# Two layers of a graph network on one core: who adds up q and k, what is prepared ahead, who clears the buffers, and the order of degrees, roots and the choice in the second layer

## The diff under test

In the first layer:

- DVE prepares two tiles ahead of the projections, and adds up q and k (`add_to_sums`, two additions of 125x512 for each tile from the second on), so PE's forty instructions of `add_sums` become four at the end. The loops on PE and DVE are written out.
- `attend` uses the banks ps_b and ps_c in turn, and waits for the tile before the last one.
- `prepare_ff` runs three tiles ahead.
- POOL keeps only the clearing of v_, of the first two tiles of k, and of b2. The rest of POOL's part goes to ACT as copies of zeros, 1024 columns each where there is room: nine behind tiles of attend, seven behind tiles of the feed-forward, and two for w1 and w2. DVE clears three of its four rows before its last tile.

In the nodes block:

- DVE's sum of counts is cut in two (two tiles, three tiles); the degrees of the first two tiles come behind product 0, those of the next three behind product 1 in a bank of their own.
- A_LAG is 5; the weighted degrees come behind product 9 instead of product 8.
- DVE makes the roots and `conv_spread` right behind the last tile, ahead of the logits and the choice. w_lin, b_lin and bo are loaded first and have a semaphore of their own (`lin_in`), so the product with w_lin waits for these and for `shifted_ready`, not for all ten loads.

```diff
@@ flow_attention, POOL
-            pool.wait_ge(s["d_out"], T + 1)
-            for part in (qkv[:, 0], qkv[:, 1, 2:], wo, mixed_w, kv_t, k_sum, q_sum):
-                nc.gpsimd.memset(part, 0.0).then_inc(s["cleared"], 1)
@@ DVE
+            def add_to_sums(t):
+                for name, of, total in (("q", q, q_sum), ("k", k, k_sum)):
+                    dve.wait_ge(s[name + "_ready"], t + 1)
...
+                    v.tensor_tensor(total[r, :], tile(of, 0) if t == 1 else total[r, :], tile(of, t),
+                                    ALU.add).then_inc(s[name + "_summed"], 1)
-            staggered(c, 4, prepare, add_biases, nothing)
+            prepare(0, 0)
+            prepare(1, 1)
+            for t in range(T):
+                if t + 2 < T:
+                    prepare(t + 2, t % 2)
+                if t >= 2:
+                    add_to_sums(t - 1)
+                add_bias("q", ps_a, q, t)
+                add_bias("k", ps_b, k, t)
+                if t == T - 1:
+                    add_to_sums(t)
+                add_bias("v", ps_c, v_, t)
...
-            prepare_ff(0, 0)
-            prepare_ff(1, 1)
-            for t in range(T):
-                if t + 2 < T:
-                    prepare_ff(t + 2, t % 2)
+            for t in range(3):
+                prepare_ff(t, t % 2)
+            for t in range(T):
+                if t + 3 < T:
+                    prepare_ff(t + 3, (t + 1) % 2)
@@ ACT
+            def clear(part):
+                n = part.shape[1] // D
+                nc.scalar.copy(part.rearrange("p (n d) -> p n d", n=n),
+                               positions.zeros[:].unsqueeze(1).broadcast_to([P, n, D])).then_inc(s["act_cleared"], 1)
...
+                if t < len(behind_mix):
+                    clear(behind_mix[t])
...
+                if t < len(behind_attend):
+                    clear(behind_attend[t])
@@ PE
-            staggered(b, 0, turn(s["in_ready"], s["turned_out"], work), project, add_sums)
+            turn_in(0, 0)
+            for t in range(T):
+                if t + 1 < T:
+                    turn_in(t + 1, (t + 1) % 2)
+                project(t, t % 2)
+            pe.wait_ge(s["q_summed"], T - 1)
+            pe.matmul(ps_q, ones, q_sum[0:NT, :], start=True, stop=True)
...
-                pe.wait_ge(s["d_out"], t + 1)
-                linear(ps_b, u, mixed_w).then_inc(s["d_done"], 1)
+                if t >= 2:
+                    pe.wait_ge(s["d_out"], t)
+                linear((ps_b, ps_c)[u], u, mixed_w).then_inc(s["d_done"], 1)
@@ nodes
-A_LAG = 4
+A_LAG = 5
+FIRST_T = 2
...
+            for n in (slice(0, FIRST_T * NT), slice(FIRST_T * NT, MID)):
+                v.reduce_sum(in_sum[r, 0, n], counts[r, :, n].rearrange("p b n -> p n b"), AX_X).then_inc(s["summed"], 1)
...
                 combine(t)
+            inverse_root()
+            dve.sem_inc(s["roots_ready"], 1)
...
+            v.tensor_scalar(conv_spread, g.ones[:], b_conv[:, 0:1], None, ALU.mult).then_inc(s["spread_ready"], 1)
...
-            inverse_root()
-            dve.sem_inc(s["roots_ready"], 1)
...
-            pe.wait_ge(s["qkv_in"], 16 * 10)
+            pe.wait_ge(s["lin_in"], 16 * 3)
             pe.wait_ge(s["spread_ready"], 1)
+            pe.wait_ge(s["shifted_ready"], 1)
```

More of the change, by code:

```diff
@@ L819, in _ @@
                     late_side(*part)
+                if t == 0:
+                    act.wait_ge(s["d_done"], T + 2)
+                if t < len(behind_attend):
+                    clear(behind_attend[t])
+            clear(w1.rearrange("p k n -> p (k n)"))
             act.wait_ge(s["f_done"], T + 2)
-            for part in (w1.rearrange("p k n -> p (k n)"), w2.rearrange("p k n -> p (k n)")):
-                for i in range(2):
-                    nc.scalar.copy(part[:, i * D:(i + 1) * D], positions.zeros[:]).then_inc(s["act_cleared"], 1)
-            act.wait_ge(s["act_cleared"], 4)
+            clear(w2.rearrange("p k n -> p (k n)"))
+            act.wait_ge(s["act_cleared"], len(behind_mix) + len(behind_attend) + 2)
         @block.tensor
@@ L1514, in _ @@
             c.link(v.tensor_scalar(top0[:], top0[:], total[:, 0:1], None, ALU.mult))
-            dve.wait_ge(s["tail_in"], 16 * 5)
-            c.link(v.reciprocal(temperature[:], temperature[:]))
-            dve.wait_ge(s["qkv_in"], 16 * 10)
-            v.tensor_scalar(conv_spread, g.ones[:], b_conv[:, 0:1], None, ALU.mult).then_inc(s["spread_ready"], 1)
-            c.link(v.tensor_tensor(b_lin, b_lin, bo, ALU.add))
             dve.wait_ge(s["row_done"], 1)
@@ L1522, in _ @@
             dve.wait_ge(s["row_ready"], 1)
+            dve.wait_ge(s["qkv_in"], 16 * 7)
             dve.wait_ge(s["fetched"], 16)
@@ L1790, in project @@
                         pe.wait_ge(s["row_ready"], 1)
+                    if not t and name == "q":
+                        pe.wait_ge(s["qkv_in"], 16 * 7)
                     for k in range(KD):
```

68 lines of the change are left out of this document (42 added, 26 removed).

## The computation

```python
edge_index = jnp.stack([src, dst])
deg = jnp.maximum(segment_sum(ones(dst.shape), dst, 1250), 1.0)
xn = _layernorm(x)
x = x + _L0_gnn_ref(xn, src, dst, deg, ...) + _L0_mix_ref(xn[None], ...)[0]
x = x + _L0_ffn_ref(_layernorm(x)[None], ...)[0]        # one expert of 16 for all nodes
xn = _layernorm(x)
x = x + _L1_gnn_ref(xn, edge_index, edge_weight, ...) + _L1_mix_ref(xn[None], ...)[0]
x = x + _L1_ffn_ref(_layernorm(x)[None], ...)[0]        # two experts of 8 for each node

# in _L0_mix_ref, flow attention over all nodes:
q = sigmoid(x @ Wq + bq); k = sigmoid(x @ Wk + bk); v = x @ Wv + bv
sink_incoming = 1.0 / einsum(q + EPS, k.sum(axis=2) + EPS)
source_outgoing = 1.0 / einsum(k + EPS, q.sum(axis=2) + EPS)
...
# in _L0_ffn_ref: one choice from the mean over all nodes
scores = softmax(mean(x, axis=1) @ Wg + bg); idx = argmax(scores)
y = gate * (x @ We[idx] + be[idx])
# in _L1_gnn_ref: weighted degrees with a loop at each node, and their inverse roots
dinv = where(deg > 0, rsqrt(deg), 0.0); norm = dinv[src] * w * dinv[dst]
```

## Where the time went without the edit

| | before |
|---|---|
| median of 3 runs | 1926.62 us (1926.17 to 1927.8) |
| profiled execution, its own time | 1927.84 us |
| its span | 1926.0 us |
| PE busy | 1701.5 us (88%) |
| DVE busy | 895.7 us (47%) |
| ACT busy | 542.1 us (28%) |
| POOL busy | 751.2 us (39%) |

### Its profile

The page is one execution under the profiler, slowest core; times in us unless marked ns, Lnnn a source line. Parts: engine busy times, 40 slices in busy tenths (PEclk is TensorE's granted clock), DMA queues, the critical chain, the costliest instruction groups (busy, mean ns, idle before and its releaser), DMA issues. The chain is left out here.

```text
span 1926.0 us, 26185 instructions
## 1 busy us (share of the span) xinstructions
PE 1701.5 (88%) x8051; PEld 1108.9 (58%) x8052; DVE 895.7 (47%) x2244; ACT 542.1 (28%) x1504; POOL 751.2 (39%) x866
## 2 busy tenths in 40 slices
PE   5589988987588888898699997799999999999998
PEld 4134434545477777544344455677677677677675
DVE  7932277345699999788566567100000000000002
ACT  0011101122488888401111134121121122122113
POOL 0577777777788888740111100400000000034005
PEclk9999989999799999999799998899999999999999
DMA  8000092000300000202200042756304400520003
GB/s 250 2 2 2 9 361 59 13 23 13 80 1 0 1 0 0 55 1 85 69 1 0 1 175 116 222 196 240 141 22 191 191 22 16 196 70 16 22 16 118
DMA packets 76225, 144.19 MB, mean 75 GB/s; under 512 B 21809, under 2 KB 23425, under 8 KB 71941
## 3 DMA queue, kind: packets, MB, share of 16 engines
q1 hardware_dynamic: 49415, 118.60, 17.4%
q0 software_dynamic: 18976, 10.95, 2.5%
q10 hardware_dynamic: 7776, 13.97, 2.2%
HBM read 107.75 MB, written 35.69 MB: 74 GB/s over the span
## 5 line engine op out<-in xcount | busy, mean ns | idle before, releaser
L338 POOL DMA_INDIRECT sorted_edges<-fa_records,fa_edge_slot x313 | 312.6, 999 | 155.3 <-issue 100.4
L2058 PEld LDWEIGHTS et_ps_h<-ex_turned,arena 128*128 128x128 f32 x3072 | 348.1, 193 | 21.5 <-issue 21.5
L2058 PE MATMUL et_ps_h<-ex_turned,arena 128*128 128x128 f32 x3072 | 348.4, 276 | 10.3 <-issue 10.3
L2068 PE MATMUL et_ps_y<-arena,et_hidden_t 128*128 x768 | 337.5, 592 | 0.0
L1968 DVE TENSOR_SCALAR ex_turned<-et_ps_t,ex_ln_g,ex_ln_b 128x128 f32<-128x128 f32 x96 | 32.8, 404 | 584.1 <-PE et_ps_t L2038 584.1
L2068 PEld LDWEIGHTS et_ps_y<-arena,et_hidden_t 128*128 128x128 f32 x768 | 142.2, 190 | 160.7 <-issue 160.7
L1054 POOL TENSOR_SCALAR ad_row<-iota,ad_edges 128x128 fp32r<-128x128 f32 x295 | 211.3, 728 | 40.3 <-PE ad_ps L1130 30.7
L1107 ACT ACTIVATE ad_row_high<-ad_row,ad_edges 128x128 fp32r<-128x128 f32 x472 | 184.2, 391 | 50.0 <-DVE ad_row L1076 34.7
L1129 PE MATMUL ad_ps<-ad_to,ad_row_high 128*128 128x320 f32 x472 | 153.0, 336 | 51.2 <-ACT ad_row_high L1107 48.2
L1939 POOL DMA_INDIRECT xn_rows<-slot_out,from_slots x10 | 12.2, 1217 | 475.6 <-POOLq L1936 472.8
L1074 DVE TENSOR_SCALAR ad_to<-iota,ad_edges 128x320 fp32r<-128x320 f32 x472 | 169.7, 419 | 9.8 <-DMA ad_edges<-sorted_edges 9.8
(11 more groups left out here) (399 smaller groups left out, 2155.0 us busy)
## 6 DMA issues: line engine op xcount, KB each, us to landing
arena<-L_ffn_W SPq DMA_DIRECT2D x16, 4096.0 KB, 18.4
slot_rows<-fa_zeros SPq DMA_DIRECT2D x1, 7424.0 KB, 28.0
slot_out<-fa_zeros SPq DMA_DIRECT2D x1, 7168.0 KB, 50.0
slot_out<-et_y ACTq DMA_DIRECT2D x24, 256.0 KB, 2.0
et_rows_in<-slot_rows ACTq DMA_DIRECT2D x24, 256.0 KB, 2.7
sorted_edges<-fa_records,fa_edge_slot POOLq DMA_INDIRECT x313
arena<-x SPq DMA_DIRECT2D x1, 2240.0 KB
neighbour<-fa_Wv SPq DMA_DIRECT2D x10, 224.0 KB
```

The lines of the kernel that those rows point to most:

```text
L338: nc.gpsimd.indirect_dma_start(g.sorted_edges, bass.IndirectOffsetOnAxis(ap=self.edge_slot[0:rows, e:e + 1], axis=0), self.records[0:rows, ...
L2058: last = pe.matmul(ps_h[:, f % 2, i, :], x.weights[:, at:at + P], turned[:, k, :], start=(k == 0), stop=(k == KD - 1))
L2068: last = pe.matmul(ps_y[:], hidden_t[:, i, :], x.weights[:, bass.ds(buffer * (2 * HALF) + (HALF + i * D), D)], start=(i == 0), stop=(i == ...
```

## On the chip

The edit saved 1.3% of the run time.

The changed kernel takes 1903.06 us (median of 4 runs, 1898.52 to 1904.98), the kernel before 1926.66 (4 runs, 1926.17 to 1927.8): a ratio of 0.9873, 95% interval 0.9854 to 0.9892, 23.6 us faster. The sum was 23.6, the time forecast 1903.0. The agreement is partly luck: the blocks give 12.5 us for the first layer, 5.6 for the degrees and 4.3 for the roots, where the sum had 11.4, 7.4 and 4.8, and 1.2 us of the measured difference belong to no part.

A forecast was written before the change was run, and what follows sets the result against it. POOL's scatters with clearing behind them were taken to bound flow attention, DVE the nodes block's tile loop, one chain its tail. First layer 11.4 (13.0 - 1.6), degrees 7.4, roots 4.8: 1926.6 - 23.6 = 1903.0 us, range 1899 to 1908.

The forecast's parts named there:

- The floor: End of flow attention: POOL's scatters and clearing alone decide; the clearing leaving POOL gains 13.0 us.
- the rival of the late attention: Flow attention: attention still ends near 490, so only 1.3 us gained there and 1913 in all; chance 0.04.
- Projections and attention: Flow attention: 2.85 us a tile saved nine times, so the attention ends about 25 us earlier, near 465.
- What the scatters pay: First layer: some 30 more DVE operations beside POOL's scatters cost 1.6 us, bounds 0 and 2.2.
- Degrees of two tiles: Nodes block: tile 0 starts 9.8 us earlier, part paid back; 7.4 us gained, bounds 6.1 and 8.7.
- The payback: Tile loop of the nodes block: third tile meeting POOL costs 2.0 us, second pair of degree operations 0.4.
- Roots ahead: Tail of the nodes block: product with w_lin follows the choice 4.7 us earlier; 4.8 us gained, estimates 2.7 to 6.2.
- The cover: Before the logits: roots, temperature and conv_spread, about 4.0 us, fit in DVE's idle 4.85 us and cost 0.
- the upper estimate: Tail of the nodes block: PE keeps full speed and the expert's bias, landing 5.7 us after its request, binds: 6.2 us.
- Sum: Whole kernel: 11.4 + 7.4 + 4.8 = 23.6 us off the median, giving 1903.0 us.

The follow-up runs named there:

- clear_back: Changed kernel with POOL's seven clearings put back behind the scatters and ACT's copies of zeros taken out: 1917.64 us, ratio 0.9958.
- before_again: The kernel before, run once more unchanged: 1926.46 us, ratio 0.9992.
- nodes_only: Flow attention of the kernel before with the second layer of the changed kernel: 1915.01 us, ratio 0.9942.
- clear_only: The kernel before with one edit, POOL's seven clearings behind the scatters moved to ACT: 1923.17 us, ratio 0.9981.
- more_adds: Changed kernel with 36 unused additions of two SBUF inputs on DVE behind the attention, beside the last scatters: 1907.33 us, ratio 0.9912.
- one_input: Changed kernel with 45 unused tensor_scalar operations of one SBUF input on DVE behind the attention, beside the last scatters: 1911.3 us.
- after: The changed kernel itself, first measurement and profile: 1903.06 us, ratio 0.9873 to the kernel before.
- after_again: The changed kernel, run once more unchanged: 1903.82 us, ratio 0.9879.
- first_only: Flow attention of the changed kernel with the second layer of the kernel before: 1913.58 us, ratio 0.9935.
- roots_back: Changed kernel with the roots, the temperature and conv_spread put back behind the choice, w_lin's loads left early: 1909.69 us.
- own_first: Changed kernel with the first layer's rows of the first two tiles loaded ahead of the other eight: 1904.84 us.
- none_on_pool: Changed kernel with the clearings left on POOL moved to DVE behind the attention: 1899.97 us, ratio 0.9862.

## Looking back

### Why the prediction was right, point by point

*The floor, 13.0.* Right, and shown by clear_back (13.8 by the medians, 12.7 behind the last scatter). The reading of the old bound was incomplete: POOL's own list set the end of the block in the first profile only. In before_again and nodes_only it was the attention, for whose last tile POOL had to wait, and the attention was late because POOL's clearing held it up. From the last scatter to the first transfer the old kernel takes 28.7, 31.6 and 32.2 us, the changed one 15.7, so this term is 13.0 to 16.5, and 15.1 on average. The price that the rival of the late attention had, 1.3 us, was too low: clear_only gained 4.3 us from its edit.

*Projections and attention, 25 us.* The period of 10.8 was right (10.73), the sum was not: 48. The failing step is the one that gave the banks and the third tile no number. It cost nothing, since the floor hides it either way.

*What the scatters pay, 1.6.* By two profiles, nothing (311.8 us of scatters after, 312.6 before). By all of them, the last scatter of the eight executions with the new flow attention (more_adds and one_input left out) starts at 471.75 on average, that of the four with the old flow attention at 469.8: 2.0, within what single executions differ by. With the 0.6 to 1.2 us seen beside L624 and the 0.10 of more_adds the term stands, within its bounds of 0 and 2.2. One part of it is clear of the spread, and it doesn't lie beside the 18 additions: from 350 us on the scatters are 2.6 to 3.9 us above 0.956 each in the eight, 1.5 to 2.1 in the four. There the tiles of the feed-forward now fall before the last scatter, and one scatter of 1.73 to 2.03 us beside DVE's last tile makes 0.8 to 1.1 of it. The first layer as a whole: the first transfer at 488.1 on average of five (after, after_again, first_only, roots_back, own_first) against 500.6 of three, 12.5 us; the forecast was 11.4.

*Degrees of two tiles, 7.4.* Measured 5.6, below the lower bound of 6.1. The failing step is the start of tile 0. The earlier trace rows showed transfers that end 12.5 to 13.5 us after the head, and I took the first layer's rows to be among the earlier of them, which put the start at 11.8. They were the late ones: tile 0 had them 13.85 after the head. So 7.7 instead of 9.8, and own_first gives the missing part back. The payback was right in size (2.1 for 2.4) and wrong in place: POOL ended at 826.49, before the third tile's slow operations came, and it was tile 0, with 14.26 us, that met it longer.

*Roots ahead, 4.8.* Measured 16.6 on average of nine against 20.9 of four: 4.3. The cover held (1.49 us left, 0.85 forecast). In the first profile the product ran at full clock, and the bias bound the expert, as the upper estimate assumed, but landed 6.1 us after it was asked for. The full clock did not come with every execution: after_again, where the product also followed the choice at once, took 2.04 us for it and 4.10 for the spreading instead of 1.10 and 2.39, and there the expert on PE was the bound, with a tail of 17.3 instead of 16.5. Of the 4.3 roots_back takes back 2.7; the rest is what the early loads of w_lin and the wait for `shifted_ready` leave, and no run divides it.

*Sum.* 12.5 + 5.6 + 4.3 = 22.4 from the blocks; 23.6 and 23.7 from the medians. The remaining 1.2 us are within what the unchanged blocks vary by. So the exact agreement is luck: 1.1 too little in one term, 2.3 too much in two, and 1.2 from nowhere; the floor that decides the first layer was the right mechanism. The profiled execution of the changed kernel had 3.1 us more from the adjacency block and 1.9 from behind the tail (983.1 against 981.2 us from the expert to the end); the second profile shows the first of these again and not the second (984.0).

### What to carry to other kernels

When two chains end together, find out what stands behind the longer one before speeding up the other, and shorten both: 48 us on the attention alone were worth 2.3 us in the block, the clearing taken off POOL alone 4.3, the two together 12.5, and the 6 us of clearing that were left another 6.1. An engine that "only" clears memory can hold up another engine's short operation for its whole length, so look at the longest duration of each group beside such work, not at its median. And measure how much an unchanged block varies between executions before a difference between two traces is explained.

### What the hardware showed that I had not expected

A `tensor_scalar` of 125x512, 0.54 us, took 2.07, 2.83 and 4.25 us when it fell beside POOL's clearing (seven in 12.99 us). The other way round, one scatter beside DVE's last tile took up to 2.03 us instead of 0.96, as in first_only:

```profile
440.87 1.34 DVE L751 MEMSET arena<- 128x1536 f32 x1 [0.46 <-DVE arena L741]
441.55 2.03 POOL L338 DMA_INDIRECT sorted_edges<-fa_records,fa_edge_slot  x1 [0.30 <-issue]
```

It began beside DVE's clearing of 1536 columns, and additions followed that without a gap. The clearing itself isn't shown to be the cause: none_on_pool has a longer one, and the scatters beside it take 0.96 us.

```profile
444.80 4.33 DVE L747 MEMSET arena<- 128x5120 f32 x1 [1.02 <-issue]
...
446.80 0.96 POOL L338 DMA_INDIRECT sorted_edges<-fa_records,fa_edge_slot  x1 [0.30 <-issue]
```

Gapless additions with two SBUF inputs lengthened each scatter by 0.19, and gapless operations with one input still by 0.08 on average. The unchanged adjacency block took between 296.7 and 304.4 us in 14 executions, and with the same flow attention the last scatter started up to 4.5 us apart; why is open.
